# A projection of the past moved ahead of the branch that ends the cross attention

### What does this kernel compute?

```python
def _L0_xattn_ref(values, keys, query, mask, Wv, Wk, Wq, Wo, bo):
    ...
    out = jnp.einsum('nhql,nlhd->nqhd', attn, v).reshape(N, Lq, EMBED)
    return out @ Wo.T + bo

def _L0_attn_ref(hidden_states, past_states, Wq, bq, Wk, bk, Wv, bv, Wo, bo, Wrq, brq, Wrk, brk, Wrv, brv, Wg, bg):
    ...
    output = _lin(_merge_heads(ctx), Wo, bo)
    rq = _split_heads(_lin(output, Wrq, brq))
    rk = _split_heads(_lin(past_states, Wrk, brk))
    rv = _split_heads(_lin(past_states, Wrv, brv))
    rscores = jnp.einsum('bhsd,pbhtd->pbhst', rq, rk) * SCALE
    ...

x = x + _L0_xattn_ref(ctx_1024, ctx_1024, _layernorm(x, axis=-1), mask_Bx1xSxS2_ik1, ...)
x = x + _L0_attn_ref(_layernorm(x, axis=-1), L0_attn_past_states, ...)
x = x + _L0_ffn_ref(_layernorm(x, axis=-1), ...)
```

### Which lines change?

The first projection (`n` = 0) is issued by TensorE at the end of the cross attention, behind the matmul that sums up the check and before TensorE waits for the flag. Its result lies in bank 0 of PSUM, which held `sc_one`; the wait ahead of it is for VectorE's first addition to `xres`, which reads that bank. PSUM is now one tensor `bank` that both stages are given, so that the result stays where the self attention's ScalarE takes it from. The semaphore that counts the projections, `pmm`, becomes `past_done` and is shared too. The self attention's loop keeps the rest of its turn 0 and leaves the matmuls out. On the general side of the branch the bank is used for other things, so the projection is done again there. The drawn inputs do not take that side.

```diff
         past_ready = sem("past_ready")
+        past_done = sem("past_done")
...
-        with ExitStack() as mem:
-            cross_attention(nc, Buffers(nc, mem), sem, a, ident, ones, xres, wr, past, rk, past_ready)
-        with ExitStack() as mem:
-            self_attention(nc, Buffers(nc, mem), sem, a, ident, ones, xres, wr, past, rk, past_ready, w1_in, w2_in, gw, b1, gate_in)
+        with ExitStack() as both:
+            bank = Buffers(nc, both).ps("bank", [P, 8, D])
+            with ExitStack() as mem:
+                cross_attention(nc, Buffers(nc, mem), sem, a, bank, ident, ones, xres, wr, past, rk, past_ready, past_done)
+            with ExitStack() as mem:
+                self_attention(nc, Buffers(nc, mem), sem, a, bank, ident, ones, xres, wr, past, rk, past_ready, past_done,
+                               w1_in, w2_in, gw, b1, gate_in)
...
-    one = mem.ps("sc_one", [P, GP, SQ])
-    three = mem.ps("sc_three", [P, 2, HG - 1, GP, SQ])
-    acc = mem.ps("acc", [P, GP, SQ])
+    one = bank[:, 0].rearrange("p (g q) -> p g q", q=SQ)
+    three = bank[:, 1:7].rearrange("p (s j) (g q) -> p s j g q", s=2, q=SQ)
+    acc = bank[:, 7].rearrange("p (g q) -> p g q", q=SQ)
...
             pe.matmul(ok_ps, sums[:, 3:4], ones[:, 0:1], start=True, stop=True).then_inc(S["oksum"], 1)
+
+            def first_past():
+
+                for c in range(CT):
+                    last = pe.matmul(one.rearrange("p g q -> p (g q)"), wr[:, c, 0:P], past[:, c, 0:D],
+                                     start=c == 0, stop=c == CT - 1)
+                return last
+
+            pe.wait_ge(past_ready, 48)
+            pe.wait_ge(S["okrow"], QT + 11)
+            first_past().then_inc(past_done, 1)
             pe.wait_ge(S["flag"], 1)
             general = pe.value_load(flag[0:1, 0:1], min_val=0, max_val=1)
             with pe.If(general):
...
                 project(range(CT), S["proj"])
-                pe.wait_ge(S["proj"], 2 * QT)
+                pe.wait_ge(S["norm"], 2 * PASSES + 2 + QT)
+                pe.wait_ge(past_done, 1)
+                first_past().then_inc(S["g_past"], 1)
+                pe.wait_ge(S["g_past"], 1)
...
-    bank = mem.ps("b_bank", [P, 8, D])
...
-                act.wait_ge(S["pmm"], n + 1)
+                act.wait_ge(past_done, n + 1)
...
                 wait(pe, S["pev_dve"] if n % 2 else S["pev_act"], n // 2)
-                for c in range(CT):
...
-                last.then_inc(S["pmm"], 1)
+                if n:
+                    for c in range(CT):
...
+                    last.then_inc(past_done, 1)
                 if n == AFTER_H:
```

More of the change, by code:

```diff
@@ L157, in transpose_tokens, with cross_attention @@
     return last
-def cross_attention(nc, mem, sem, a, ident, ones, xres, wr, past, rk, past_ready):
+def cross_attention(nc, mem, sem, a, bank, ident, ones, xres, wr, past, rk, past_ready, past_done):
     xn = mem.sb("xn", [P, QT, D])
@@ L192, in cross_attention @@
     flag = mem.sb("flag", [1, 1], I32)
-    one = mem.ps("sc_one", [P, GP, SQ])
-    three = mem.ps("sc_three", [P, 2, HG - 1, GP, SQ])
-    acc = mem.ps("acc", [P, GP, SQ])
+    one = bank[:, 0].rearrange("p (g q) -> p g q", q=SQ)
+    three = bank[:, 1:7].rearrange("p (s j) (g q) -> p s j g q", s=2, q=SQ)
+    acc = bank[:, 7].rearrange("p (g q) -> p g q", q=SQ)
     top = probs[:, 1:3].rearrange("p s j g q -> p (s j g) q").rearrange("p (t h) q -> p t h q", h=HG)
     g_probs = probs[:, 0].rearrange("p j g q -> p (j g) q")[:, 0:HG]
-    four = three[:].rearrange("p s j g q -> p (s j) g q")[:, 0:HG, 0]
+    four = three.rearrange("p s j g q -> p (s j) g q")[:, 0:HG, 0]
     spare = three[:, 0, 0:2].rearrange("p j g q -> p (j g) q")
     vo_ps = [three[:, 0, 2]] + [three[:, 1, n] for n in range(HG - 1)]
-    proj = [one[:].rearrange("p g q -> p (g q)"), three[:, 0, 2].rearrange("p g q -> p (g q)")]
+    proj = [one.rearrange("p g q -> p (g q)"), three[:, 0, 2].rearrange("p g q -> p (g q)")]
     ok_ps = three[0:1, 1, 0, 0, 0:1]
@@ L212, in cross_attention @@
         "g_free", "g_row", "g_mask", "g_tile", "g_sc", "g_arg", "g_exp", "g_pv", "g_max", "g_top", "g_fin", "g_dv",
-        "g_zero", "g_den")}
+        "g_zero", "g_den", "g_past")}
     kt_in = [sem(f"kt_in{k}") for k in range(RING)]
@@ L346, in body @@
                     act.wait_ge(S["score"], 2 * tile + 1)
-                    act.activation(probs[:, u % SLOTS, 0], one[:], ACT.Exp, bias=bias[:, 0, at]).then_inc(S["exp"], 1)
+                    act.activation(probs[:, u % SLOTS, 0], one, ACT.Exp, bias=bias[:, 0, at]).then_inc(S["exp"], 1)
                     act.wait_ge(S["score"], 2 * tile + 2)
@@ L391, in general_vector @@
                     dve.memset(den_g, 0.0).then_inc(S["g_zero"], 1)
-                    dve.memset(acc[:], 0.0).then_inc(S["g_zero"], 1)
-                    dve.memset(acc2[:], 0.0).then_inc(S["g_zero"], 1)
+                    dve.memset(acc, 0.0).then_inc(S["g_zero"], 1)
+                    dve.memset(acc2, 0.0).then_inc(S["g_zero"], 1)
                 steps = 1 + 2 * CT if turn == 0 else 1 + 3 * CT
@@ L427, in general_vector @@
             dve.tensor_copy(dsum[:].rearrange("p n b q -> p (n b) q"), spare).then_inc(S["g_zero"], 1)
-            dve.tensor_copy(raw[:, 0], acc[:]).then_inc(S["g_zero"], 1)
-            dve.tensor_copy(raw[:, 1], acc2[:]).then_inc(S["g_zero"], 1)
+            dve.tensor_copy(raw[:, 0], acc).then_inc(S["g_zero"], 1)
+            dve.tensor_copy(raw[:, 1], acc2).then_inc(S["g_zero"], 1)
             dve.wait_ge(S["g_zero"], 7)
@@ L486, in body @@
                         dve.wait_ge(S["pv"], NT)
-                        dve.tensor_copy(raw[:, 0], acc[:]).then_inc(S["raw"], 1)
+                        dve.tensor_copy(raw[:, 0], acc).then_inc(S["raw"], 1)
                     if u % 2 == 0 and not (isinstance(i, int) and U * i + u >= ADDED):
@@ L503, in _ @@
                     dve.wait_ge(S["pv"], PASSES * NT)
-                tail(dve.tensor_tensor(tok[:, part], acc[:] if n == PASSES - 1 else raw[:, n], tmp[:, part], ALU.mult))
+                tail(dve.tensor_tensor(tok[:, part], acc if n == PASSES - 1 else raw[:, n], tmp[:, part], ALU.mult))
             uniform()
@@ L686, in _, with self_attention @@
                 project(range(CT), S["proj"])
-                pe.wait_ge(S["proj"], 2 * QT)
+                pe.wait_ge(S["norm"], 2 * PASSES + 2 + QT)
+                pe.wait_ge(past_done, 1)
+                first_past().then_inc(S["g_past"], 1)
+                pe.wait_ge(S["g_past"], 1)
             with pe.Else():
                 pe.nop()
-def self_attention(nc, mem, sem, a, ident, ones, xres, wr, past, rk, past_ready, w1_in, w2_in, gw, b1, gate_in):
+def self_attention(nc, mem, sem, a, bank, ident, ones, xres, wr, past, rk, past_ready, past_done, w1_in, w2_in, gw, b1, gate_in):
     KT = NP * SP_ // P
@@ L754, in self_attention @@
     S = {n: sem("b_" + n) for n in (
-        "past_lo", "past_hi", "wk_in", "w_in", "brk_in", "brv_in", "bias_in", "wg_in", "pmm", "pev_act", "pev_dve", "dv", "tok_ps",
+        "past_lo", "past_hi", "wk_in", "w_in", "brk_in", "brv_in", "bias_in", "wg_in", "pev_act", "pev_dve", "dv", "tok_ps",
         "tok_dve", "tok_act", "own_sc", "own_max", "own_shift", "own_sub", "own_exp", "own_pv", "own_take",
@@ L787, in _ @@
             half = SP_ // 2
-            sp.wait_ge(S["pmm"], 8)
+            sp.wait_ge(past_done, 8)
             sp.dma_start(past[:, :, 0:half], pastv[1][:, :, 0:half]).then_inc(S["past_lo"], 16)
-            sp.wait_ge(S["pmm"], 16)
+            sp.wait_ge(past_done, 16)
             sp.dma_start(past[:, :, half:], pastv[1][:, :, half:]).then_inc(S["past_hi"], 16)
@@ L793, in _ @@
             sp.dma_start(b1[:], a["b1_c"]).then_inc(gate_in, 16)
-            sp.wait_ge(S["pmm"], 32)
+            sp.wait_ge(past_done, 32)
             w1v = a["w1"].rearrange("e (t p) f -> e p t f", p=P)
@@ L956, in _ @@
                 if n % 2:
-                    dve.wait_ge(S["pmm"], n + 1)
+                    dve.wait_ge(past_done, n + 1)
                     dve.tensor_tensor(rv[:, n // 2], slots[:, 1], row_bias[:, 0], ALU.add).then_inc(S["pev_dve"], 1)
@@ L1080, in _ @@
                 wait(pe, S["pev_dve"] if n % 2 else S["pev_act"], n // 2)
-                for c in range(CT):
[L1082 to L1086, removed]
-                last.then_inc(S["pmm"], 1)
+                if n:
+                    for c in range(CT):
+                        if n % 2:
+                            lhs, rhs = past[:, c, k * P:(k + 1) * P], wrv[:, c]
+                        else:
+                            lhs, rhs = (wrk[:, c, (k % CT) * P:(k % CT + 1) * P],
+                                        past[:, c, (k // CT) * D:(k // CT + 1) * D])
+                        last = pe.matmul(slots[:, n % 2], lhs, rhs, start=c == 0, stop=c == CT - 1)
+                    last.then_inc(past_done, 1)
                 if n == AFTER_H:
```

### Where does the old version spend its time?

How to read it: one execution, slowest core, us unless ns; L and a number is a source line. 1 busy time by engine, 2 the same in 40 slices (tenths; PEclk the granted TensorE clock), 3 DMA queues, 4 the chain that set the end, 5 groups by cost and what they waited for, 6 DMA issues and landing times. The chain is left out here.

```text
span 1423.2 us, 39242 instructions
## 1 busy us (share of the span) xinstructions
PE 1310.0 (92%) x15594; PEld 697.6 (49%) x15594; DVE 1052.0 (74%) x508; ACT 1024.1 (72%) x1450; POOL 22.9 (2%) x20
## 2 busy tenths in 40 slices
PE   4999999999999799999999999989999899599998
PEld 2555555555555455555555555545464454344443
DVE  4999999999999899999999999832624565421101
ACT  2999999999999799999999999701210773132221
POOL 2000000000000000000000000000200000000000
PEclk8999999999999999999999999999999999699999
DMA  6445444445444344444444544250100300999990
GB/s 248 145 135 156 149 137 156 149 136 155 147 139 155 118 151 134 156 151 135 156 150 136 156 148 137 74 172 30 32 0 0 120 2 2 339 343 397 399 355 17
DMA packets 101239, 214.12 MB, mean 150 GB/s; under 512 B 9647, under 2 KB 10159, under 8 KB 101181
## 3 DMA queue, kind: packets, MB, share of 16 engines
q1 hardware_dynamic: 101180, 213.32, 45.4%
HBM read 212.76 MB, written 0.52 MB: 150 GB/s over the span
## 5 line engine op out<-in xcount | busy, mean ns | idle before, releaser
L470 DVE TENSOR_TENSOR rk<-rk,probs 128x4096 f32<-128x4096 f32 x194 | 858.4, 4425 | 23.2 <-ACT probs L349 16.1
L349 ACT ACTIVATE probs<-sc_three,bias 128x1536 f32<-128x1536 f32 x392 | 606.5, 1547 | 0.0
L539 PE MATMUL sc_one<-qt,kt 32*128 32x256 f32 x1572 | 446.8, 403 | 52.1 <-ACT probs L347 47.4
L539 PE MATMUL sc_three<-qt,kt 32*128 32x256 f32 x4716 | 452.2, 403 | 0.0
L569 PE MATMUL acc<-probs,nat 128*32 128x256 f32 x6272 | 421.5, 386 | 6.3 <-DVE raw L487 6.3
L539 PEld LDWEIGHTS sc_one<-qt,kt 32*128 32x128 f32 x1572 | 262.8, 185 | 237.4 <-ACT probs L347 213.5
L347 ACT ACTIVATE probs<-sc_one,bias 128x512 f32<-128x512 f32 x392 | 271.8, 693 | 9.8 <-PE sc_three L539 9.7
L539 PEld LDWEIGHTS sc_three<-qt,kt 32*128 32x128 f32 x4716 | 278.6, 185 | 0.0
L569 PEld LDWEIGHTS acc<-probs,nat 128*32 128x32 f32 x6272 | 164.1, 109 | 205.4 <-issue 131.7
L846 ACT ACTIVATE rk<-b_bank,brk_c 128x512 f32<-128x512 f32 x16 | 11.0, 685 | 113.2 <-PE b_bank L1086 113.2
L358 ACT ACTIVATE x_junk<-msk 128x256 f32<-128x256 int32 x198 | 84.3, 426 | 0.0
(11 more groups left out here) (251 smaller groups left out, 863.2 us busy)
## 6 DMA issues: line engine op xcount, KB each, us to landing
kt<-in_ctx_k SPq DMA_DIRECT2D x196, 256.0 KB, 2.7
nat<-in_ctx_v SPq DMA_DIRECT2D x196, 256.0 KB, 3.1
w<-in_w SPq DMA_DIRECT2D x16, 2048.0 KB, 18.2
msk<-in_mask_c SPq DMA_DIRECT2D x66, 384.0 KB, 3.1
rk<-in_w SPq DMA_DIRECT2D x8, 2048.0 KB, 16.7
wr<-in_w SPq DMA_DIRECT2D x4, 2048.0 KB, 13.8
past<-in_w SPq DMA_DIRECT2D x4, 2048.0 KB, 17.7
past<-in_past_t SPq DMA_DIRECT2D x1, 2048.0 KB, 16.6
```

The lines of the kernel that those rows point to most:

```text
L349: act.activation(probs[:, u % SLOTS, 1:HG], three[:, u % 2], ACT.Exp, bias=bias[:, 1, at]).then_inc(S["exp"], 1)
L470: dve.tensor_tensor(into, into, probs[:, u % SLOTS:u % SLOTS + 2], ALU.add).then_inc(S["den"], 1)
L539: return pe.matmul(out, keys[rows], qt[rows, of], start=True, stop=True, tile_position=(HD * j, 0))
```

### How long did it take before?

| | us |
|---|---|
| median of 3 runs | 1426.59 |
| the 3 runs | 1423.07 to 1427.11 |
| the profiled execution, its own time | 1425.05 |
| its span in the profile | 1423.2 |
| TensorE (PE) busy in the span | 1310.0 (92%) |
| VectorE (DVE) busy | 1052.0 (74%) |
| ScalarE (ACT) busy | 1024.1 (72%) |
| L1086, the 32 projections, first to last start | 936.0 to 1102.3 |

### What happened to the run time?

Change in run time: -0.25%.

| | before | after |
|---|---|---|
| median of 15 runs each, us | 1425.14 | 1421.88 |
| lowest and highest, us | 1423.05 to 1427.23 | 1418.82 to 1424.18 |
| span of the profiled execution, us | 1423.2 | 1421.9 |

The ratio is 0.9975, with a 95% interval of 0.9968 to 0.9982: 3.6 us faster (1425.14 x 0.0025), between 2.6 and 4.6. (The two medians lie 3.3 us apart; the ratio is not exactly the quotient of the medians.) The two profiled executions lie only 1.3 us apart, as executions of one kernel spread over some 5 us, so the trace is read piece by piece and not by its span.

What follows compares the result with a forecast made beforehand. One chain through TensorE was taken to set the pace around the boundary. Boundary at 938.4 plus a 5.1 us first projection gives 943.5 against 944.53, a 1.0 us gain: 1425.3 us expected, between 1421.0 and 1428.5.

Steps and rivals of the forecast that it cites:

- the gain, put at 1.0 us: At the boundary and the next stage's first projection: that stretch ends at 943.5 against 944.53, so 1.0 us is gained.
- TensorE's idle stretch could hold a projection at the full clock: Behind the small matmul: the eight moved matmuls run at the warm pace, 3.43 us, from 930.15 to about 933.6.
- the projections behind it shift as one: In the new stage: the projections after the first all move together by the gain, and so does the rest.
- TensorE would come to the branch 2.6 us later: At the branch: in-order TensorE reads the flag, there at 931.0, only behind the eight matmuls, up to 2.6 us later.
- the boundary would move by 2.4 us: At the stages' boundary: TensorE's sequencer releases the others, so it moves from 936.0 to about 938.4, less any slack.
- the clock would be low again at the start of the stage: At the new stage's head: the clock returns some 3 us after TensorE begins, so the first projection takes 5.1 us.
- The way to the slower side: At the branch: a full queue costs TensorE more, 3.4 us lost instead of saved, about 1429 us; slower given 0.04.

### Why the prediction's range held and two of its steps failed

The boundary is the moment at which all engines, having read the flag and branched, begin the self attention. The small matmul is the one that sums up the check; VectorE makes the flag of its result. The idle stretch is TensorE's, between the two.

The prediction was 1425.3 us, between 1421.0 and 1428.5, most likely within 0.3% of before. Measured were 1421.88 us and a ratio of 0.9975 (0.9968 to 0.9982). The range and the class held; the gain, put at 1.0 us, was 3.6 us. That both held owes more to their width than to the mechanism: the time lies 0.9 us above the range's lower end, the ratio 0.0005 inside the 0.3% with an interval that reaches past it, and two of the sum's terms were wrong.

**Main cause: one projection left the stage in which TensorE has no idle time, and the stage did not start later for it.** It is worth 3.43 us, a projection at the full clock. With the same eight matmuls ahead of the branch but the projection done again in its old place the kernel took 1426.58 us, a ratio of 1.0000 (0.9989 to 1.0012) to before, and with twelve 0.9999 (0.9990 to 1.0008); with the projection taken out, in two separate timings, it was 0.9975 and 0.9973. The clock held in the profiled executions of the twelve and of the changed kernel alike, so that it does not explain the difference between these. Sharing the PSUM tensor alone gave 0.9999. So the 3.6 us are the projection taken out, and neither the filling nor the sharing.

**Right: that TensorE's idle stretch could hold a projection at the full clock,** and that the projections behind it shift as one. The moved one took 3.7 us; from the first transposes to the start of the last projection it is 151.4 us before (947.97 to 1099.32) and 151.3 us after (943.73 to 1095.07).

**Failed: that TensorE would come to the branch 2.6 us later, because it reads the flag only behind its matmuls, and that the boundary would move by 2.4 us with it.** (Why 2.4 and not 2.6 is not said.) The prediction took the profile's naming of TensorE's sequencer as the releaser for a proof that TensorE was the last. The boundary came 5.7 and 5.8 us behind the small matmul in two executions, against 6.1 us before and 5.8 us with the shared PSUM alone: no delay. With 16 matmuls ahead of the branch it came 7.6 us behind, with 24 11.0 us, both times 0.33 us after TensorE's last matmul. But TensorE was past the flag long before: the DMA packet that brings it the instructions behind the branch began 1.9 to 2.0 us after the flag was written, with no matmul ahead of the branch as with 8, 12 and 16, and with 24 at 935.8 us, while they ran until 941.5. (That this packet belongs to the branch is inferred from its distance to the flag.) What waits for the matmuls is the meeting of the engines at the block's end. So the stage begins at the later of two times: 5.7 to 6.1 us behind the small matmul, which is the way of flag, branch and meeting, and 0.33 us behind TensorE's last matmul. One projection ends 3.8 us behind the small matmul's start (934.89 against 931.07) and stays under the first; the slack was 936.78 - 0.33 - 934.89 = 1.6 us. This replaces the 2.4 us of the sum by zero and is the larger part of what was missing.

The Trainium skill, "TensorE: Matmul & The Clock Gate", section "Architectural detail: the array is 16× 32×32, not 1× 128×128", gives TensorE's instruction queue a depth of 64. As an estimate from that figure, twenty-four matmuls with their 24 weight loads would fit in it, and so the engine's sequencer could be at the branch while they run. The trace agrees in that the packet came 5.8 us before the 24 matmuls had ended. No row shows how full the queue was, and with 24 the packet came 1.9 us later than with 16 or fewer, for which these runs show no cause.

**Failed: that the clock would be low again at the start of the stage.** It stayed at 1.00 in both executions of the changed kernel, and the stage's first projection took 3.51 us, not 5.1. Ahead of the boundary TensorE had been idle for 1.89 and 2.0 us instead of 5.88. It need not hold, though: in the kernel that filled the stretch with eight matmuls and kept all 32 projections TensorE was idle for 2.31 us, the clock fell between 937 and 938, and the projection took 5.20 us.

**Those 1.6 us are seen in the trace, and most of them not in the total.** With twelve matmuls in the idle stretch and all 32 projections kept, the clock held, and the stretch from the small matmul to the transposes was 1.8 us shorter than before; the kernel took 1424.94 us, ratio 0.9999 (0.9990 to 1.0008), where 1.6 us would be 0.9989, just outside. The changed kernel agrees: its stretch is 5.4 us shorter, its time 3.6 us, and 5.4 lies outside that interval (2.6 to 4.6). The other timings go the same way: timed again, the changed kernel gained 3.8 us where its stretch was 5.3 us shorter; with the projection done twice it was 2.3 against 3.5 us; done three times, 0.7 us were lost where the stretch was the same. In all five timings whose profile shows the clock held, 0.8 to 1.8 us of the stretch's gain are missing in the time, and in the two whose profile shows it fallen at the boundary, nothing is missing. Each of these differences is uncertain by 1 us or more, and they share the timings of the kernel before. Part of the difference may lie in later stages, where the clock falls in some executions and not in others: from the transposes to the experts' stage it took 267.8 to 270.8 us, and that stage 205.5 or about 208.5 us, in eight executions of seven kernels. In four of the five executions in which the clock held at the boundary it fell at the end of the projections, near 1105 to 1110 us, and in one of the three in which it had fallen before; a stretch with that fall was 1.3 us or more longer. That would take back what the held clock gives, but eight profiles are too few to tell, and no experiment here settles it.

The two failed steps pull one way, 2.4 and 1.6 us, and only the first shows in the time: 1.0 + 2.4 = 3.4 us, against 3.6 measured. The way to the slower side, a branch that costs more behind a full queue, did not come about: even with 24 matmuls ahead of the branch the boundary came 0.33 us after they ended, and the clock held.

### What carries over to other kernels?

Work of one engine that is ready early can be put into the idle time in which all engines wait for a flag, branch and meet. Here it cost nothing as long as its last instruction ended ahead of the meeting, about 5.4 us behind the small matmul; beyond that one projection more moved the meeting by its full 3.4 us (from 7.6 to 11.0 us). A sequencer named as the releaser at such a meeting is not a sign that its engine was the last, and a gain read in one stretch of a trace is to be set against the spread of the stages behind it before it is counted.

### What did the runs show of the hardware?

- To branch on the flag, meet and start the next stage took 4.7 to 5.1 us here, from the flag's writing to VectorE's next operation, in five kernels; VectorE had no work in it. The Trainium skill, "Runtime: NRT & Kernel Launch", section "Instruction fetch mechanics", says that a taken branch out of the instructions at hand must wait until its target is fetched by DMA. The trace agrees in that the DMA engines, otherwise still, moved 25 GB/s in the microsecond from 932 to 933 of the kernel before, where the flag had been written at 931.0; the profile marks these packets as instructions.
- With 16 matmuls queued ahead of the branch TensorE's instructions of behind it were fetched as soon after the flag as with none (1.9 us), and the next stage began 0.33 us behind the last of them: the branch passed them, the meeting waited.
- After 1.89 to 2.0 us without a matmul TensorE's clock held, after 2.31 us it fell from 2.4 to 1.2 GHz, and that about 1 us after the matmuls had begun again. After 5.57 to 5.88 us it had fallen in both kernels. These are one or two executions each and mark no limit. With the clock low for the greater part of it a projection took 5.1 to 5.7 us instead of 3.4 to 3.5.
